# Gate and up of the last two shared blocks as one two by two block product with seven products

### What does this kernel compute?

```
def _swiglu(x, wg, wu, wd):
    return jax.nn.silu(x @ wg) * (x @ wu) @ wd
...
shared = _swiglu(Xf, Wg_s, Wu_s, Wd_s)      # Xf: 2048 x 512, wg and wu: 512 x 1024, wd: 1024 x 512
...
specialist = jnp.einsum('etd,te->td', eout, w_full)
return (shared + specialist).reshape(b, s, d)
```

### What does the change do?

Block 9 stays as it was. Blocks 10 and 11 become a pair, after block 9. For each chunk of 128 hidden features gate and up of both blocks are a two by two product of blocks: the rows of the left factor are gate (A1) and up (A2), the columns of the right one the two sets of tokens (B11, B21 and B12, B22), and the inner dimension is halved into 256 features each. It is computed by seven products (Winograd's form of Strassen's scheme) instead of eight. VectorE makes the sums of the weights (S1 to S4) for each chunk and those of the tokens (T1 to T4) once, during block 9; the raw weights are loaded again for each chunk, and seven left factors are split into `h` and `l`. VectorE combines the seven products, in four banks in turn, into gate and up of the two blocks. The first block's down product follows a chunk behind, as before; the second block's hidden values are kept (`hid_2`), and its eight down products run at the end, in banks 0 to 3. The results of the pair are added into `z`. Some semaphores are shared that were separate; that part is left out here.

```diff
     FIRST_SHARED = E + 1
-    BLOCKS = E + 4
+    BLOCKS = E + 2
     def tiles(b):
...
-        before_shared = at("before_shared", 112 * K, [P, 3, 4, D])
+        before_shared = at("before_shared", 112 * K, [P, 4, D])
+        PRODUCTS = (("A11", "B11"), ("S1", "T1"), ("S3", "T3"), ("S2", "T2"), ("A12", "B21"), ("S4", "B22"), ("A22", "T4"))
+        RIGHT_AT = {"B11": 48 * K, "B22": 56 * K, "T1": 120 * K, "T3": 128 * K, "T2": 136 * K, "B21": 144 * K, "T4": 152 * K}
+        right, right_raw = {}, {}
+        for name, o in RIGHT_AT.items():
+            right[name] = {"h": at(f"{name}_h", o, [P, 2, BT], F32R), "l": at(f"{name}_l", o + 4 * K, [P, 2, BT], F32R)}
+            right_raw[name] = at(f"{name}_raw", o + 4 * K, [P, 2, BT])
+        right_raw["B12"] = at("B12_raw", 152 * K, [P, 2, BT])
+        SETS = 3
+        left, left_raw = [], []
+        for n, o in enumerate((0, 14 * K, 188 * K)):
+            left.append({"h": at(f"left{n}_h", o, [P, 7, 2, P], F32R), "l": at(f"left{n}_l", o + 7 * K, [P, 7, 2, P], F32R)})
+            whole = at(f"left{n}_raw", o + 7 * K, [P, 7, 2, P])
+            left_raw.append({name: whole[:, m, :, :] for m, (name, _) in enumerate(PRODUCTS)})
+            left_raw[n]["A21"] = at(f"A21_{n}_raw", 28 * K + n * K, [P, 2, P])[:]
+            left_raw[n]["all"] = whole
+        LEFT_PARTS = ((0, 4), (4, 7))
+        z = at("z", 64 * K, [P, 2, 4, D])
+        p1 = at("p1", 80 * K, [P, BT])
+        u_sum = at("u_sum", 82 * K, [P, BT])
+        u_p5 = at("u_p5", 84 * K, [P, BT])
+        u_p7 = at("u_p7", 86 * K, [P, BT])
+        up_2 = at("up_2", 88 * K, [P, BT])
+        gate_2 = at("gate_2", 90 * K, [P, BT])
+        gate_1 = at("gate_1", 92 * K, [P, BT])
+        up_1 = at("up_1", 94 * K, [P, BT])
+        hid_2 = at("hid_2", 160 * K, [P, FC, BT])
         small = [202 * K]
...
+        PAIR_N = FC * BLOCKS
+        PAIR_W = PIECES * (LAST_UNIT + 1)
+        PAIR_X = prepared(BLOCKS - 1)
+        PAIR_DOWN = downs(BLOCKS, 0)
+        def set_in(s):
+            return 16 * len(range(s % SETS, LAST_UNIT + 1, 3)) + 32 * (s // SETS + 1)
         TAIL_IN = 6
...
@@ -453,27 +502,54 @@
             b = FIRST_SHARED
             sp.wait_ge(sem("gate"), FC * b + 1)
             load_unit(2 * b + 1)
+            wait(sp, "tail_owner_in", end * 16)
+            sp.dma_start(before_shared[:], acc[BT:2 * BT, :].rearrange("(k p) d -> p k d", p=P)).then_inc(sem("before_in"), 16)
+            sp.dma_start(out[0:BT, :], acc[0:BT, :]).then_inc(sem("out"), 16)
+            def load_right(name, n, half):
+                for k in range(4):
+                    sp.dma_start(right_raw[name][:, :, k * P:(k + 1) * P],
+                                 rows(x2t, 4 * n + k).rearrange("p (c q) -> p c q", c=DC)[:, 2 * half:2 * half + 2, :]
+                                 ).then_inc(sem(f"in_x{E + n}"), 16)
+            def load_left(s):
+                f = slice(s * P, (s + 1) * P)
+                r = left_raw[s % SETS]
+                for half in range(2):
+                    c = slice(2 * half, 2 * half + 2)
+                    sp.dma_start(r[f"A1{half + 1}"], wg_s[:, f].rearrange("(c p) f -> p c f", p=P)[:, c, :]
+                                 ).then_inc(sem(f"in_gate{s % SETS}"), 16)
+                    sp.dma_start(r[f"A2{half + 1}"], wu_s[:, f].rearrange("(c p) f -> p c f", p=P)[:, c, :]
+                                 ).then_inc(sem(f"in_up{s % SETS}"), 16)
             wait(sp, "added", 16 * adds(E))
-            load_turned(xq_raw[(b + 1) % 2], b + 1, f"in_x{b + 1}")
-            wait(sp, "tail_owner_in", end * 16)
-            sp.dma_start(before_shared[:], acc[BT:T, :].rearrange("(n k p) d -> p n k d", k=4, p=P)
-                         ).then_inc(sem("before_in"), 16)
-            sp.dma_start(out[0:BT, :], acc[0:BT, :]).then_inc(sem("out"), 16)
-            def store_shared(b):
+            load_right("B12", 3, 0)
+            load_right("B11", 2, 0)
+            load_right("B22", 3, 1)
+            load_right("B21", 2, 1)
+            sp.wait_ge(sem("up"), FC * b + 4)
+            load_left(0)
+            sp.wait_ge(sem("w_l"), PAIR_W - 2)
+            load_left(1)
+            sp.wait_ge(sem("down"), downs(b, 3))
+            load_left(2)
+            sp.wait_ge(sem("gate"), FC * b + FC)
+            sp.dma_start(z[:], acc[2 * BT:T, :].rearrange("(n k p) d -> p n k d", k=4, p=P)).then_inc(sem("before_in"), 16)
+            for k in range(4):
+                sp.wait_ge(sem("z_done"), k + 1)
+                sp.dma_start(rows(out, 4 + k), y[b % 2][:, k, :]).then_inc(sem("out0"), 16)
+            for s in range(SETS, FC):
+                sp.wait_ge(sem("products"), 7 * (s - SETS) + 7)
+                load_left(s)
+            for n in range(2):
                 for k in range(4):
-                    n = b - FIRST_SHARED
-                    sp.wait_ge(sem("z_done"), 4 * n + k + 1)
-                    sp.dma_start(rows(out, 4 * (n + 1) + k), y[b % 2][:, k, :]).then_inc(sem(f"out{n}"), 16)
-            for b in range(FIRST_SHARED, BLOCKS):
-                store_shared(b)
-                if b + 2 < BLOCKS:
-                    sp.wait_ge(sem(f"out{b - FIRST_SHARED}"), 64)
-                    load_turned(xq_raw[b % 2], b + 2, f"in_x{b + 2}")
+                    sp.wait_ge(sem("z_done"), 4 + 4 * n + k + 1)
+                    sp.dma_start(rows(out, 8 + 4 * n + k), z[:, n, k, :]).then_inc(sem(f"out{n + 1}"), 16)
             sp.wait_ge(sem("out"), 16)
-            for n in range(BLOCKS - FIRST_SHARED):
-                sp.wait_ge(sem(f"out{n}"), 64)
+            sp.wait_ge(sem("out0"), 64)
+            sp.wait_ge(sem("out1"), 64)
+            sp.wait_ge(sem("out2"), 64)
...
@@ -928,6 +1004,54 @@
                 turn_tail(t + 1)
                 down(1, range(0, 4)).then_inc(sem("tail_down"), 1)
+            def pair_down(m):
+                c = m % FC
+                u = units(FIRST_SHARED)[c // 4]
+                pe.wait_ge(sem("hT_l"), PAIR_N + m + 1)
+                if m == 0:
+                    pe.wait_ge(sem("z_done"), 4)
+                for k in range(4):
+                    if m == FC:
+                        pe.wait_ge(sem("combined"), 7 * (FC - 1) + (1, 5, 6, 7)[k])
+                    product(pe, bank[(4 if m < FC else 0) + k][:], lambda a, _: hT[a][:, m % 2, k * P:(k + 1) * P],
+                            lambda a, _: dn[u % 3][a][:, c % 4, :], range(1), first=c == 0, last=c == FC - 1
+                            ).then_inc(sem("down"), 1)
+            def pair_product(f, n):
+                b = PRODUCTS[n][1]
+                pe.wait_ge(sem("w_l"), PAIR_W + 2 * f + (1 if n < 4 else 2))
+                if f == 0:
+                    pe.wait_ge(sem("xq_l"), PAIR_X + n + 1)
+                product(pe, bank[(7 * f + n) % 4][:], lambda h, d: left[f % SETS][h][:, n, d, :],
+                        lambda h, d: right[b][h][:, d, :], range(2)).then_inc(sem("products"), 1)
+            def pair_chunk(f):
+                if f == 0:
+                    pe.wait_ge(sem("silu"), PAIR_N)
+                    pe.wait_ge(sem("hid"), PAIR_N)
+                wait(pe, "combined", 7 * (f - 1) + 1)
+                pair_product(f, 0)
+                wait(pe, "combined", 7 * (f - 1) + 5)
+                pair_product(f, 1)
+                wait(pe, "combined", 7 * (f - 1) + 6)
+                pair_product(f, 2)
+                wait(pe, "combined", 7 * (f - 1) + 7)
+                pair_product(f, 3)
+                if f > 0:
+                    pair_down(f - 1)
+                pe.wait_ge(sem("first_kept"), f + 1)
+                pair_product(f, 4)
+                pe.wait_ge(sem("combined"), 7 * f + 2)
+                pair_product(f, 5)
+                pe.wait_ge(sem("combined"), 7 * f + 4)
+                pair_product(f, 6)
             end = None
             for b in range(BLOCKS):
...
                         tail_tile(b, t)
+            for f in range(FC):
+                pair_chunk(f)
+            for m in range(FC - 1, 2 * FC):
+                pair_down(m)
...
@@ -1183,12 +1311,54 @@
                     k = prepared_in(b, c)
                     if k is not None:
                         next_tokens(b, k, c)
+                    if b == FIRST_SHARED and 4 <= c < FC - 1:
+                        pair_right(*((0, 2), (2, 5), (5, 7))[c - 4])
+                    if b == FIRST_SHARED and c == FC - 1:
+                        pair_left(0)
                     if b == 1 and c == TAIL_IN:
                         act.wait_ge(sem("x1_out"), 16 * NT)
                         act.wait_ge(sem("x2t_out"), 16 * NT)
                         tail_tokens(1)
                     for u, k in todo[1:]:
                         piece(u, k)
+            def pair_right(m, n):
+                for k in range(m, n):
+                    name = PRODUCTS[k][1]
+                    act.wait_ge(sem(f"in_x{E + 2}"), 128)
+                    act.wait_ge(sem(f"in_x{E + 3}"), 128)
```

(152 more changed lines are left out.)

### Where does the old version spend its time?

The page is one execution under the profiler, slowest core; times in us unless marked ns, Lnnn a source line. Parts: engine busy times, 40 slices in busy tenths (PEclk is TensorE's granted clock), DMA queues, the critical chain, the costliest instruction groups (busy, mean ns, idle before and its releaser), DMA issues.

```text
span 1422.4 us, 19926 instructions
## 1 busy us (share of the span) xinstructions
PE 1415.2 (99%) x7132; PEld 1224.3 (86%) x7132; DVE 676.1 (48%) x1446; ACT 437.7 (31%) x705; POOL 189.3 (13%) x234
## 2 busy tenths in 40 slices
PE   9999999999999999999999999999999999999999
PEld 7888888888888888898989889898898988888887
DVE  7955666656665677443343424233152525232222
ACT  4521222121222235343343424233252525231211
POOL 3500111211121132011001110101101010100000
PEclk9999999999999999999999999999999999999999
DMA  5811222322222266363516133252425162621000
GB/s 181 246 38 62 95 74 74 104 80 74 74 90 95 74 202 213 115 197 52 200 30 208 30 103 127 45 200 37 135 95 161 62 172 79 184 84 60 0 30 30
DMA packets 81666, 149.81 MB, mean 105 GB/s; under 512 B 10464, under 2 KB 20704, under 8 KB 79536
## 3 DMA queue, kind: packets, MB, share of 16 engines
q1 hardware_dynamic: 65312, 117.76, 24.1%
q0 software_dynamic: 9760, 18.93, 6.8%
q10 hardware_dynamic: 6528, 12.22, 3.2%
HBM read 109.90 MB, written 40.04 MB: 105 GB/s over the span
## 4 chain that ended last, share of the span: by engine, by line
PE 99%; DVE 1%; POOL 0%; issue 0%; ACT 0%; POOLq 0%; DVEq 0%
PE bank L240 92%; PE bank L702 2%; PE bank L725 1%; PE bank L906 1%; PE bank L855 1%; PE bank L719 0%; PE bank L651 0%; PE bank L605 0%; PE bank L862 0%; DVE y L1604 0%; PE bank L733 0%; PE bank L643 0%; DVE xn L1234 0%; POOL spent L519 0%; DVE dn_l L1222 0%
## 5 line engine op out<-in xcount | busy, mean ns | idle before, releaser
L1572 DVE TENSOR_TENSOR hid<-bank,hid 128x384 f32<-128x384 f32 (+1 forms) x96 | 57.8, 602 | 355.6 <-PE bank L240 355.6
L240 PE MATMUL bank<-dn_h,hT_h 128*128 128x512 f32 x416 | 167.1, 402 | 0.3 <-DVE hT_l L1222 0.3
L240 PE MATMUL bank<-dn_h,hT_l 128*128 128x512 f32 x416 | 163.2, 392 | 0.0
L240 PE MATMUL bank<-dn_l,hT_h 128*128 128x512 f32 x416 | 162.8, 391 | 0.0
L240 PE MATMUL bank<-xq_h,gate_h 128*128 128x384 f32 (+1 forms) x384 | 136.2, 355 | 0.1
L240 PE MATMUL bank<-xq_h,gate_l 128*128 128x384 f32 (+1 forms) x384 | 136.1, 354 | 0.0
L240 PE MATMUL bank<-xq_l,gate_h 128*128 128x384 f32 (+1 forms) x384 | 135.7, 353 | 0.0
L240 PE MATMUL bank<-xq_h,up_h 128*128 128x384 f32 (+1 forms) x384 | 135.6, 353 | 0.0
L240 PE MATMUL bank<-xq_h,up_l 128*128 128x384 f32 (+1 forms) x384 | 135.4, 353 | 0.0
L240 PE MATMUL bank<-xq_l,up_h 128*128 128x384 f32 (+1 forms) x384 | 135.3, 352 | 0.0
L1126 ACT ACTIVATE hid<-bank 128x384 f32<-128x384 f32 (+1 forms) x96 | 50.6, 528 | 224.0 <-PE bank L240 224.0
(11 more groups left out here) (231 smaller groups left out, 2797.6 us busy)
## 6 DMA issues: line engine op xcount, KB each, us to landing
adj_t<-in_adj_dram SPq DMA_DIRECT2D x16, 1024.0 KB, 5.5
gate_raw<-in_L_ffn_Wg_dram SPq DMA_DIRECT2D x16, 1024.0 KB, 5.5
up_raw<-in_L_ffn_Wu_dram SPq DMA_DIRECT2D x16, 1024.0 KB, 9.1
dn_raw<-in_L_ffn_Wd_dram SPq DMA_DIRECT2D x16, 1024.0 KB, 11.4
x_t<-in_x_dram SPq DMA_DIRECT2D x24, 256.0 KB, 6.5
slots<-x2row ACTq DMA_DIRECT2D x12, 512.0 KB, 4.2
e_x<-slots ACTq DMA_DIRECT2D x22, 256.0 KB, 2.6
acc<-x SPq DMA_DIRECT2D x16, 256.0 KB, 2.0
```

Of the source, the lines that this page charges most:

```text
L240: mm = pe.matmul(o, lhs(a, c), rhs(b, c), start=first and n == 1, stop=last and n == 3 * len(chunks))
L1572: dve.tensor_tensor(hid[:, c % 2, 0:w], bank[2 + c % 2][:, 0:w], hid[:, c % 2, 0:w], ALU.mult).then_inc(sem("hid"), 1)
```

### What were the times without the change?

| what | value |
| --- | --- |
| median of 3 runs | 1424.02 us |
| profiled execution, its own time | 1424.09 us |
| its span | 1422.4 us |
| PE busy | 1415.2 us, 99% of the span, 7132 matmuls |
| PE weight loads busy | 1224.3 us, 86% |
| VectorE (DVE) busy | 676.1 us, 48% |
| ScalarE (ACT) busy | 437.7 us, 31% |
| chain that ended last | PE 99%, DVE 1% |
| 1291 to 1356 us: DVE busy, ACT busy, DMA share | 15.92 us, 11.74 us, 0.10 |
| 1291 to 1356 us: granted TensorE clock | 1.00 |

### What happened to the run time?

About level: a run takes 0.39% less time than it did.

| | before | after |
| --- | --- | --- |
| median | 1424.09 us (6 runs, 1423.73 to 1424.39) | 1418.74 us (6 runs, 1417.30 to 1419.54) |
| ratio after to before | | 0.9961 (95% interval 0.9949 to 0.9974) |
| span of the profiled execution | 1422.4 us | 1417.1 us |
| matmuls | 7132 | 7084 |
| VectorE (DVE) busy | 676.1 us, 48% | 746.4 us, 53% |

A forecast was written before the change was run, and what follows sets the result against it. The prediction took TensorE's gapless matmuls to set the end in the shared blocks: 1424.0 - 10.9 (fewer matmuls) + 0.3 (first chunk) + 2.8 (pair's end) = 1416.2 us. With small waits it expected 1416.5 us, range 1414.8 to 1420.0.

The forecast's parts named there:

- 48 matmuls at 0.227 us give 10.9 us: In the shared blocks' gate and up, seven products replace eight per hidden chunk: 48 matmuls fewer on TensorE's path, 10.9 us saved.
- VectorE becomes almost full but stays second: In each chunk of the pair, VectorE needs an estimated 10.6 us while TensorE needs 12.3 us for 54 matmuls.
- The price of an operation on VectorE: For VectorE's work in each chunk, 0.69 us for 512 columns and 1.22 us for 1024.
- four sums of 256 columns: Part of VectorE's added work in each chunk, put at 1.5 us within the 10.6 us.
- the banks come free about 1 us before TensorE comes back to them: In the chunks, the order of VectorE's sums frees the banks about 1 us before TensorE returns to them.
- the first chunk waits about 0.3 us: In the pair's first chunk, with no down product between, TensorE waits about 0.3 us for the second sum.
- TensorE stands still for about 2.8 us: At the pair's end, nothing covers the last chunk's sum, multiplication, rounding and remainder: 2.08 us plus one sum of 0.69 us.
- small waits: An allowance without a stated place that takes the forecast from 1416.2 to 1416.5 us.
- the strongest way to the other side: Semaphore waits between VectorE's dependent operations make its chunk about 14.2 us, giving back 15 us, about 1431 us; slower: chance 0.07.

### Why was the prediction nearly right, and the step that missed?

**The main cause.** The changed kernel is faster by 5.4 us at the median (1424.09 to 1418.74 us) because TensorE, which sets the end, runs 48 matmuls fewer, worth 10.9 us, and gives back 5.1 us of it by standing still and by a lower clock. (The two make 5.8 us; the other 0.4 us are less than the traces vary ahead of the shared blocks, 1.45 us.) With the seventh product computed twice in each chunk, so that the 48 matmuls were back, the kernel took 1429.78 us, and TensorE's stretch over the chunks grew by 10.88 us.

**Point by point.**

- That 48 matmuls at 0.227 us give 10.9 us: right, and shown by putting them back.
- That VectorE becomes almost full but stays second, at about 10.6 us for a chunk of 12.3 us: right that it stays second, but the chunk was sized 0.6 us too long, and before it was not "nearly idle" but busy for a quarter of the time. From 1297 to 1384 us its busy time rose from 21.6 to 69.7 us, and TensorE was busy in all of these 87 us. With three more additions of 512 columns in each chunk the time stayed (1419.32 us), and where VectorE waited for nobody in that run its chunk was 11.78 us; less the 1.81 us of the three, it needs 9.97 us. The forecast added up durations, and operations that do not depend on one another overlap (the three additions start 0.60 us apart and last 0.69 us each). The price of an operation on VectorE that the forecast took from rows of before held (0.69 us for 512 columns, 1.22 for 1024); its four sums of 256 columns, put at 1.5 us, last 0.42 us each, so 1.7 in all. The Trainium skill, "VectorE: DVE Perf Modes", in its section "The TRN2 errata — SBUF-src ops pay a fixed extra latency per instruction", gives (N+151)/0.96 ns for a float32 `tensor_tensor` addition of N columns, which is 691 ns for 512; by it 1224 ns for 1024 columns and 424 ns for 256 are estimates. The trace agrees within 2%: 692, 1215 and 418 to 425 ns.
- That the banks come free about 1 us before TensorE comes back to them: in a middle chunk (from 1353 us on) the sums ended 2.3 to 3.2 us before TensorE's next product in the same bank, so this held with more room than said.
- That the first chunk waits about 0.3 us: the wait was 0.29 us in the trace's idle time, but the starts of the matmuls were set back by 0.6 us in all, as the matmuls right behind it also follow at a larger distance (0.68 us between two starts in place of 0.227, then 1.50 us for six distances in place of 1.36).
- That TensorE stands still for about 2.8 us at the end of the pair: nearly right. It was 2.90 us of idle time, 3.06 us by the starts. The 0.3 us that the sum added for small waits named no wait.
- That the strongest way to the other side is VectorE's chunk at 14.2 us: it did not come. The dependent sums followed one another with no more than about 0.1 us between them.

**The step that missed** is the size of "TensorE stands still for about 2.8 us" as the whole price of the end of the pair. The sum took TensorE to go on at its pace of before, so slower matmuls behind the gap stood in it as nothing. In the trace it went on at half clock: a granted clock of 0.51 over the 3 us behind the gap, starts 0.43 us apart, and the first nine matmuls took 1.47 us longer than at the usual distance. With the gap filled by twelve matmuls whose output nothing uses, the down product came no earlier, but the clock stayed at 1.00 and the kernel took 1417.23 us, 1.5 us less. The nine matmuls lost only 0.16 us there, so the clock is 1.31 of the 1.47 us. The Trainium skill, "TensorE: Matmul & The Clock Gate", section "What's actually happening", says that a clock gate in front of the array passes all or half of the pulses, set by "how busy the PE has been recently". The traces agree: in the pair the levels are 1.00 and 0.50, and the lower one comes only behind the long gap.

The terms as measured add up: -10.9 + 0.6 + 3.06 + 1.47 = -5.8 us, against -5.7 us between the two traces from the shared blocks' start to the last four additions. The forecast's terms gave -7.8 us. Of the missing 2 us the slow matmuls behind the gap are 1.5 (the clock 1.3), and the two waits 0.3 each.

The gap itself was a matter of order, not of the seven products: with the first block's second last down product moved behind the last product, so that it covered the last chunk's sums, the kernel took 1414.95 us (0.9934 of the kernel before, 0.9917 to 0.9951).

### What carries over to other kernels?

A scheme that trades matmuls for sums pays where the engine of the matmuls sets the end and the one that does the sums has room in each step: count both for one step, not over the kernel. At the end of such a pipeline look for the chain that no matmuls cover any more, and keep back some independent work for it. Price an idle stretch of TensorE as the idle time and also the slower matmuls behind it (here 3.06 and 1.47 us).

### What did the runs show of the hardware?

- 2.90 us of idleness were enough to bring TensorE to half clock, after 163 us with hardly a gap (1220.8 to 1384.3 us). In the changed kernel the clock fell within the gap: TensorE stood still from 1384.64 us on, the granted clock was 1.00 from 1384.75 to 1387.00 us and 0.53 from there to 1387.50, and the matmuls came back at 1387.54. It can also fall later. With the seventh product computed twice, the same gap ended at 1398.37 us; the first seven matmuls then started at nearly the usual distance, and the next eight distances were 0.41 to 0.43 us. TensorE by stretch in that run (stretch, us, PE busy, granted clock, DMA share, GB/s):

```profile
1395.00:1398.00 3.00, 0.47 (x3) 1.00 0.00 0
1398.00:1400.00 2.00, 1.63 (x7) 0.96 0.03 8
1400.00:1403.00 3.00, 3.00 (x9) 0.50 0.00 0
1403.00:1406.00 3.00, 3.00 (x14) 0.95 0.15 57
```

- Nor, it seems, does it come each time. Of six runs of the changed kernel five had a mean granted clock of 0.998 or 0.999 over the span, and the one with 1.000 was the fastest, 1417.30 us. With the gap filled or covered all runs had 1.000, and the spread fell from 2.2 us to 0.9 and 0.5 us. With three more additions in each chunk, which leave the gap as it is, it was the same: four runs at 0.998 or 0.999 took 1418.47 us or more, and the fifth, at 1.000, 1416.95 us. That the clock makes the wider spread is likely by these numbers; no run was made for it alone, no trace of a run at 1.000 with the gap was kept, and the start of the shared blocks alone varies by 1.45 us between the traces.
- Operations on VectorE that do not depend on one another overlap: three additions of 0.69 us each took 1.89 us together and held the next one up by only 1.81 us.
